# Cross-attention on eight cores: four batches of array-tiled matmuls a head instead of five, and GpSimd sums two more tiles of probabilities

## Chip, cores and metric

One Trainium2 chip, 8 cores, each running the same program on its own share of the queries. The metric is the device time in microseconds of the slowest core. The texts call the engines PE (TensorE), ACT (ScalarE), DVE (VectorE), POOL (GpSimd) and SP (the DMA-issuing SyncE).

## The reference

Grouped-query cross-attention with low-rank additions to every projection, in float32:

```python
def _lora_linear(x, W, A, B): return x @ W + 2.0 * (x @ A @ B)
q = _lora_linear(x, Wq, Aq, Bq)          # x (4, 512, 1024), 32 heads of 32
k = _lora_linear(ctx, Wk, Ak, Bk)        # ctx (4, 1601, 1024), 8 key heads of 32
v = _lora_linear(ctx, Wv, Av, Bv)        # 4 query heads share one key head
attn = softmax(q k^T / sqrt(32))
out = x + _lora_linear(attn v, Wo, Ao, Bo)
```

## The kernel before

Each core takes one batch element and 256 of its 512 queries. It computes queries, keys and values first (to about 125 us), then works through the 8 key heads ("heads" below), each with its 4 query heads, that is 1024 query columns, and 1601 keys in 13 tiles of 128 (the one with 65 rows comes first, `KEY_ORDER`). Every engine has its queue written out by hand; semaphores join them.

A head n has 13 slots t, one for each key tile. In a slot:
- PE issues two second-score matmuls (`second_scores`, L960): keys on partitions, 512 query columns each. They use three PSUM banks in turn, so each waits for the exponential three before it (`exp_done`).
- ACT takes the exponential of each (`exp`, L596) into `probs[:, t]`. It has the row's maximum already inside the matmul, since the negated maxima are stacked as rows of the queries.
- For those maxima PE computes scores ahead of time in the other orientation (`first_scores`, L947), two matmuls a "pair", and DVE reduces each pair to a maximum (`read_pair`, L714). There are 16 pairs a head, 23 pairs ahead of need: one a slot and an extra one in three slots (`EXTRA_PAIRS`). Pairs use two halves of a PSUM buffer, so a pair waits until the one two before it is read.
- When a head's pairs are read, DVE turns the maxima and ACT copies them into the stack of the next head's queries (`stack_max`, L617) at `MAX_SLOTS`, two behind slot 8 and two behind slot 10.

At some slots PE then runs a batch (`batch`) of matmuls whose stationary side is only 32 columns wide, so that four query heads lie side by side in the array. A unit is such a set for one tile: `context_tile` (L974, values times probabilities) or a block of `denominators` (L988, ones times probabilities, which gives the softmax's row sums). To need fewer blocks, some tiles of probabilities are summed before: `RUNS` names three runs. POOL does it in the order of `ADD_ORDER`, by an addition (L451) or, for the tiles of `BY_DMA`, by issuing an accumulating DMA of 512 KB (L449). Tiles 0 and 12 are in no run and have blocks of their own (`SINGLES`). `CONTEXTS` and `BLOCKS` say at which slot each unit is issued; slots from 13 on lie in the next head. In a slot directly behind a batch, the first pair stands ahead of the second scores.

Between heads: behind exponential 3 of head n + 1 ACT copies context and sums out of PSUM (L605), DVE makes reciprocals at slots 4, 5 and 6, POOL multiplies (`divide`, L456) and, once ACT has copied the product's high half (L609, behind exponential 9), subtracts it for the low half (`attn_low`, L460). Both stand among POOL's additions (`DIVIDE_BEHIND`, `LOW_BEHIND`). From slot 8 of head 6 on the pairs have ended and products with Wo (`o_product`, L1007) stand in the slots. SP loads the stacked queries and keys for head n + 3 (L372, L365) when the second scores of head n are done. After the last head come its remaining units, 12 product matmuls, one block, the copy and division, and the rest of the products.

## Time and profile before

| | |
|---|---|
| median of the runs | 330.95 us (330.34 to 363.42, 3 runs) |
| profiled execution, its own time | 330.52 us |
| its span on the slowest core | 328.7 us (cores: 327.0 to 328.7) |
| busy: PE, PE weight loads | 313.7 us, 231.2 us |
| busy: DVE, ACT, POOL | 204.7 us, 189.8 us, 134.6 us |
| granted TensorE clock, mean of a core | 0.995 to 1.000 |

The time is that of the program as the device reports it; the span is from the first to the last instruction of one core in one execution, 1.8 us less here. Busy times of engines overlap. PE's is modelled from issue and counts a matmul that waits in its pipeline.

### The profile page before, as it was taken

The numbers are of one execution on the slowest core, as the hardware profiler recorded it, in microseconds if no ns is written. First come the engines' busy times: TensorE is split into PE (matmuls) and PEld (weight loads), VectorE is DVE, ScalarE is ACT, GpSimd is POOL, SyncE is SP. The second block draws the span as 40 slices with busy tenths as digits, with TensorE's granted clock in tenths as the row PEclk, the third lists the DMA queues.
The fourth block names the chain that finished last, engine by engine and source line by source line (L and its number), as shares of the span: only waits on it lengthen the run. The fifth ranks groups of instructions, "written<-read, shape, count | busy, mean of one in ns | idle before, by whom it ended". The sixth has DMA issues, their size and how long they took to land.

```text
span 328.7 us, 6047 instructions; the slowest of 8 cores (327.0 to 328.7 us)
## 1 busy us (share of the span) xinstructions
PE 313.7 (95%) x2404; PEld 231.2 (70%) x2404; DVE 204.7 (62%) x274; ACT 189.8 (58%) x368; POOL 134.6 (41%) x105
## 2 busy tenths in 40 slices
PE   3999979999999899999999999999999999999995
PEld 2899858999999777665665665666656555666674
DVE  2467796423839997767776676768767675540063
ACT  4464564542822038666776876857856777865610
POOL 2000310210410113575477387466466745746610
PEclk9999999999999999999999999999999999999999
DMA  6999626899475000593891991973995806936734
GB/s 151 307 271 321 198 65 163 289 228 262 162 151 140 0 0 2 109 191 83 158 195 28 174 204 37 191 158 64 177 240 124 162 0 128 198 126 115 143 100 158
DMA packets 22635, 49.07 MB, mean 149 GB/s; under 512 B 2768, under 2 KB 12496, under 8 KB 22608
## 3 DMA queue, kind: packets, MB, share of 16 engines
q1 hardware_dynamic: 18000, 31.92, 34.9%
q0 software_dynamic: 4608, 16.78, 27.7%
q8 instruction: 19, 0.31, 0.4%
q14 instruction: 8, 0.07, 0.1%
HBM read 23.82 MB, written 3.15 MB: 82 GB/s over the span
## 4 chain that ended last, share of the span: by engine, by line
PE 83%; ACT 4%; DVE 4%; DMA 4%; SPq 3%; issue 1%; ACTq 0%
PE first L947 17%; PE bank L960 15%; PE bank L974 15%; PE first L1007 7%; PE first L820 7%; PE bank L988 5%; PE bank L850 4%; PE bank L860 3%; PE first L860 3%; SPq L365 2%; DMA wq_raw<-in_wq 2%; DMA wo_raw_early<-in_wo 2%; ACT probs L596 2%; PE first L850 2%; PE bank L862 2%; PE first L862 1%
## 5 line engine op out<-in xcount | busy, mean ns | idle before, releaser
L714 DVE TENSOR_REDUCE part_max<-first 128x1 f32<-128x804 f32 x128 | 121.7, 987 | 34.0 <-PE first L947 32.6
L596 ACT ACTIVATE probs<-bank 128x512 f32<-128x512 f32 (+1 forms) x208 | 110.2, 599 | 45.8 <-PE bank L960 35.5
L947 PE MATMUL first<-k_stack,q_stack 96*128 96x402 f32 x256 | 74.0, 370 | 1.1 <-DVE part_max L714 0.9
L960 PE MATMUL bank<-q_stack,k_stack 128*128 128x512 f32 (+1 forms) x208 | 72.4, 412 | 2.3 <-ACT probs L596 2.3
L451 POOL TENSOR_TENSOR run_sum<-probs 128x1024 f32<-128x1024 f32 x24 | 59.6, 2485 | 32.9 <-ACT probs L596 32.9
L947 PEld LDWEIGHTS first<-k_stack,q_stack 96*128 96x128 f32 x256 | 42.1, 189 | 27.3 <-DVE part_max L714 15.7
L974 PE MATMUL bank<-probs,values 128*32 128x256 f32 (+1 forms) x832 | 53.2, 384 | 0.0
L960 PEld LDWEIGHTS bank<-q_stack,k_stack 128*128 128x128 f32 (+1 forms) x208 | 38.0, 185 | 15.8 <-ACT probs L596 10.9
L449 POOL DMA_DIRECT2D run_sum<-probs x32 | 27.7, 867 | 40.8 <-DMA run_sum<-probs 30.8
L974 PEld LDWEIGHTS bank<-probs,values 128*32 128x32 f32 (+1 forms) x832 | 23.0, 109 | 23.2 <-ACT probs L596 8.3
L418 POOL TENSOR_TENSOR values<-v_parts 128x256 f32<-128x256 f32 (+1 forms) x13 | 9.6, 743 | 64.0 <-ACT v_parts L535 64.0
L820 PE MATMUL first<-x_parts,chunk 128*128 128x256 f32 x192 | 28.8, 315 | 6.2 <-ACT chunk L484 5.4
L820 PEld LDWEIGHTS first<-x_parts,chunk 128*128 128x128 f32 x192 | 27.6, 221 | 7.1 <-DVE x_parts L651 4.2
L850 PE MATMUL bank<-chunk,wkv 128*128 128x384 f32 (+2 forms) x168 | 28.0, 318 | 1.9 <-DVE chunk L685 1.6
L850 PEld LDWEIGHTS bank<-chunk,wkv 128*128 128x128 f32 x168 | 25.3, 188 | 4.0 <-DVE wkv L696 3.8
L685 DVE TENSOR_TENSOR chunk<-ctx_raw,chunk 128x256 fp32r<-128x256 f32 (+2 forms) x36 | 15.8, 502 | 18.3 <-ACT chunk L515 18.3
L860 PE MATMUL bank<-wkv,chunk 128*128 128x512 f32 (+1 forms) x64 | 23.6, 396 | 0.0
L451 POOL TENSOR_TENSOR run_sum<-run_sum,probs 128x1024 f32<-128x1024 f32 x8 | 19.8, 2480 | 1.1
L425 POOL TENSOR_TENSOR chunk<-ctx_raw,chunk 128x384 fp32r<-128x384 f32 x4 | 4.1, 1016 | 35.9 <-ACT chunk L515 35.9
L862 PE MATMUL bank<-wkv,chunk 128*128 128x256 f32 (+1 forms) x64 | 17.9, 280 | 0.0
L646 DVE TENSOR_TENSOR chunk<-wq_raw,chunk 128x1024 fp32r<-128x1024 f32 (+2 forms) x10 | 10.1, 1012 | 10.6 <-ACT chunk L487 7.4
L515 ACT ACTIVATE chunk<-ctx_raw 128x384 fp32r<-128x384 f32 (+2 forms) x40 | 15.8, 460 | 1.5 <-DMA ctx_raw<-in_ctxT 1.5
(85 smaller groups left out, 330.7 us busy)
## 6 DMA issues: line engine op xcount, KB each, us to landing
run_sum<-probs POOLq DMA_DIRECT2D x32, 512.0 KB, 5.6
k_stack<-keys SPq DMA_DIRECT2D x24, 201.0 KB, 4.2
wq_raw<-in_wq SPq DMA_DIRECT2D x7, 512.0 KB, 7.5
ctx_raw<-in_ctxT SPq DMA_DIRECT2D x16, 192.0 KB, 7.3
q_stack<-q_scr SPq DMA_DIRECT2D x24, 128.0 KB, 4.4
wo_raw<-in_wo SPq DMA_DIRECT2D x5, 512.0 KB, 6.0
wq_raw<-in_wkv SPq DMA_DIRECT2D x8, 256.0 KB, 8.5
ctx_raw<-in_ctxT SPq DMA_DIRECT2D x16, 128.0 KB, 2.7
```

The costliest lines, as they stand in the source:

```text
L449: nc.gpsimd.dma_start(run_sum[:, j, :], probs[:, tile, :], accum_op=ALU.add).then_inc(moved[j], 16)
L451: nc.gpsimd.tensor_tensor(run_sum[:, j, :], probs[:, run[0], :] if i == 1 else run_sum[:, j, :], probs[:, tile, :], ALU.add).then_inc(adde ...
L596: nc.scalar.activation(probs[0:rows, t, h * BANK:(h + 1) * BANK], second[j % NSB][0:rows, :], ACT.Exp, scale=SCALE).then_inc(exp_done, 1)
L714: nc.vector.tensor_reduce(part_max[:, u, half:half + 1], first[:, 2 * half:2 * half + 2, 0:CH], AX.XY, ALU.max).then_inc(first_read, 1)
L820: last = nc.tensor.matmul(q_bank[m // 2][:, m % 2 * QN:(m % 2 + 1) * QN], wq_parts[:, k % WQ_PARTS, wp, m * P:(m + 1) * P], x_parts[:, k, ...
L850: last = nc.tensor.matmul(bank[K_BANKS[c][m]][:, 0:n], wkv[:, k, wp, m * P:(m + 1) * P], x[:, xp, k, 0:n], start=k == 0 and i == 0, stop=k ...
L860: nc.tensor.matmul(target[0:rows, :], x[:, 0, k, t0:t0 + rows], wkv[:, k, :, KV:2 * KV], start=k == 0, stop=k == KT - 1)
L862: last = nc.tensor.matmul(target[0:rows, 0:KV], x[:, 1, k, t0:t0 + rows], wkv[:, k, 0, KV:2 * KV], start=False, stop=k == KT - 1, skip_gro ...
L947: last = nc.tensor.matmul(first[:, c, 0:CH], q_stack[n % NS][0:S3, u * P:(u + 1) * P], k_stack[n % NS][0:S3, c * CH:(c + 1) * CH], start=T ...
L960: nc.tensor.matmul(second[j % NSB][0:rows_of(kt), :], k_stack[n % NS][:, kt * P:kt * P + rows_of(kt)], q_stack[n % NS][:, h * BANK:(h + 1) ...
L974: last = nc.tensor.matmul(context_ps[h * HD:(h + 1) * HD, :], values[0:rows, n, kt, :], probs[0:rows, t, h * QN:(h + 1) * QN], start=t == ...
L1007: nc.tensor.matmul(o_bank[u], attn_parts[:, k, xp, qt * P:(qt + 1) * P], wo_parts[k][:, wp, nn * BANK:(nn + 1) * BANK], start=k == 0 and i ...
```

## The change

The batches behind slots 5, 8, 10, 13 and 16, with 3, 4, 3, 4 and 4 units, become four behind slots 6, 9, 13 and 16, with 4 units each. Tile 0 and tile 12 are put into runs 0 and 2, so a head has 3 blocks instead of 5, all at slot 16, run 0's ahead of the context tile there. POOL does 6 additions and 4 DMAs a head instead of 4 and 4, in a new order: tile 0 directly behind tile 2, tile 9's DMA behind the addition of tile 10, tile 12 at the end. The extra pairs move from slots 1, 6 and 11 to 1, 4 and 7. The division follows tile 6's DMA and the low half tile 8's. The last head keeps its runs and its two single blocks; all of its blocks stand behind its last context tile, and tile 9's DMA behind the addition of tile 10. An exponential that overwrites tile 0 or 12 waits for its addition instead of its block.

```diff
--- before.py
+++ after.py
@@ -64,40 +64,44 @@
 HEAD = 23
 
 KEY_ORDER = (NT - 1, *range(NT - 1))
-EXTRA_PAIRS = (1, 6, 11)
+EXTRA_PAIRS = (1, 4, 7)
 assert NT + len(EXTRA_PAIRS) == PAIRS
-RUNS = ((1, 2, 5, 8), (3, 4, 6, 9), (7, 10, 11))
-SINGLES = (0, 12)
+RUNS = ((1, 2, 0, 5, 8), (3, 4, 6, 9), (7, 10, 11, 12))
 BY_DMA = (5, 6, 8, 9)
-ADD_ORDER = ((0, 2), (1, 4), (0, 5), (1, 6), (0, 8), (1, 9), (2, 10), (2, 11))
+ADD_ORDER = ((0, 2), (0, 0), (0, 5), (1, 4), (1, 6), (0, 8), (2, 10), (1, 9), (2, 11), (2, 12))
 ADDS = sum(t not in BY_DMA for _, t in ADD_ORDER)
 MOVES = [sum(t in BY_DMA for t in r) for r in RUNS]
-SUMMED = {t for r in RUNS for t in r}
-
-
-def added_up_to(tile):
-
-    run = next(j for j, r in enumerate(RUNS) if tile in r)
-    tile = max(tile, RUNS[run][1])
+
+
+LAST_ALONE = (0, 12)
+LAST_RUNS = tuple(tuple(t for t in r if t not in LAST_ALONE) for r in RUNS)
+LAST_ADD_ORDER = ((0, 2), (1, 4), (0, 5), (1, 6), (0, 8), (2, 10), (1, 9), (2, 11))
+LAST_BLOCKS = ((None, 0), (None, 12), (0, None), (1, None), (2, None))
+
+
+def added_up_to(tile, last):
+
+    runs, order = (LAST_RUNS, LAST_ADD_ORDER) if last else (RUNS, ADD_ORDER)
+    run = next(j for j, r in enumerate(runs) if tile in r)
+    if tile == runs[run][0]:
+        tile = runs[run][1]
     if tile in BY_DMA:
-        return "moved", run, 16 * (1 + sum(t in BY_DMA for r, t in ADD_ORDER[:ADD_ORDER.index((run, tile))] if r == run))
-    return "added", run, 1 + sum(t not in BY_DMA for _, t in ADD_ORDER[:ADD_ORDER.index((run, tile))])
-
-
-CONTEXTS = {5: (0, 1, 2), 8: (3, 4, 5, 6), 10: (7, 8), NT: (9, 10, 11), NT + 3: (12,)}
-BLOCKS = {10: ((None, 0),), NT: ((0, None),), NT + 3: ((None, 12), (1, None), (2, None))}
+        return "moved", run, 16 * (1 + sum(t in BY_DMA for r, t in order[:order.index((run, tile))] if r == run))
+    return "added", run, 1 + sum(t not in BY_DMA for _, t in order[:order.index((run, tile))])
+
+
+CONTEXTS = {6: (0, 1, 2, 3), 9: (4, 5, 6, 7), NT: (8, 9, 10, 11), NT + 3: (12,)}
+BLOCKS = {NT + 3: (0, 1, 2)}
 BATCH_SLOTS = {at % NT for at in (*CONTEXTS, *BLOCKS)}
-BLOCK_ORDER = [block for at in sorted(BLOCKS) for block in BLOCKS[at]]
-RUN_BLOCK = {run: i for i, (run, _) in enumerate(BLOCK_ORDER) if run is not None}
-SINGLE_BLOCK = {tile: i for i, (_, tile) in enumerate(BLOCK_ORDER) if tile is not None}
+BLOCK_ORDER = [run for at in sorted(BLOCKS) for run in BLOCKS[at]]
 NB = len(BLOCK_ORDER)
 assert [t for at in sorted(CONTEXTS) for t in CONTEXTS[at]] == list(range(NT))
-assert sorted([*SUMMED, *SINGLES]) == list(range(NT)) and sorted(SINGLE_BLOCK) == sorted(SINGLES)
-assert sorted(RUN_BLOCK) == list(range(len(RUNS)))
+assert sorted(t for r in RUNS for t in r) == list(range(NT)) and sorted(BLOCK_ORDER) == list(range(len(RUNS)))
+assert sorted([*LAST_ALONE, *(t for r in LAST_RUNS for t in r)]) == list(range(NT))
 
 COPY_SLOT = 3
 RECIP_SLOTS = (4, 5, 6)
-DIVIDE_BEHIND, LOW_BEHIND = 5, 9
+DIVIDE_BEHIND, LOW_BEHIND = 6, 8
 HIGH_SLOT = 9
 MAX_SLOTS = (8, 8, 10, 10)
 NSB = 3
@@ -291,7 +295,7 @@
 
         def summed(n, tile):
 
-            how, run, count = added_up_to(tile)
+            how, run, count = added_up_to(tile, n == NKV - 1)
             if how == "moved":
                 return moved[run], n * MOVES[run] * 16 + count
             return added, n * ADDS + count
@@ -438,18 +442,19 @@
                 add_values(i)
 
             def add_tile(n, j, tile):
-                run = RUNS[j]
-                i = run.index(tile)
+                run = (LAST_RUNS if n == NKV - 1 else RUNS)[j]
+                i, rows = run.index(tile), rows_of(KEY_ORDER[tile])
                 if i == 1 and n >= 1:
-                    pool.wait_ge(denom_done, (n - 1) * NB + RUN_BLOCK[j] + 1)
+                    pool.wait_ge(denom_done, (n - 1) * NB + BLOCK_ORDER.index(j) + 1)
                 pool.wait_ge(exp_done, exps(n, tile))
                 if i > 1:
                     pool.wait_ge(*summed(n, run[i - 1]))
                 if tile in BY_DMA:
                     nc.gpsimd.dma_start(run_sum[:, j, :], probs[:, tile, :], accum_op=ALU.add).then_inc(moved[j], 16)
                 else:
-                    nc.gpsimd.tensor_tensor(run_sum[:, j, :], probs[:, run[0], :] if i == 1 else run_sum[:, j, :],
-                                            probs[:, tile, :], ALU.add).then_inc(added, 1)
+                    so_far = probs[:, run[0], :] if i == 1 else run_sum[:, j, :]
+                    nc.gpsimd.tensor_tensor(run_sum[0:rows, j, :], so_far[0:rows], probs[0:rows, tile, :],
+                                            ALU.add).then_inc(added, 1)
 
             def divide(n):
                 pool.wait_ge(recip_done, (n + 1) * len(RECIP_SLOTS))
@@ -461,9 +466,9 @@
                                         ALU.subtract).then_inc(attn_lo, 1)
 
             for n in range(NKV):
-                for i, (j, tile) in enumerate(ADD_ORDER):
+                for i, (j, tile) in enumerate(LAST_ADD_ORDER if n == NKV - 1 else ADD_ORDER):
                     add_tile(n, j, tile)
-                    if (n, i) == (0, 1):
+                    if (n, tile) == (0, 4):
                         add_values(NT - 1)
                     if n >= 1 and tile == DIVIDE_BEHIND:
                         divide(n - 1)
@@ -586,10 +591,7 @@
                 if n >= 1:
 
                     act.wait_ge(context_done, (n - 1) * NT + t + 1)
-                    if t in SUMMED:
-                        act.wait_ge(*summed(n - 1, t))
-                    else:
-                        act.wait_ge(denom_done, (n - 1) * NB + SINGLE_BLOCK[t] + 1)
+                    act.wait_ge(*summed(n - 1, t))
                 for h in range(HALVES):
                     j = n * TILES + t * HALVES + h
                     act.wait_ge(second_ready, j + 1)
@@ -599,7 +601,7 @@
             def copy_context(n):
 
                 act.wait_ge(context_done, (n + 1) * NT)
-                act.wait_ge(denom_done, (n + 1) * NB)
+                act.wait_ge(denom_done, (NKV - 1) * NB + len(LAST_BLOCKS) if n == NKV - 1 else (n + 1) * NB)
                 if n >= 1:
                     act.wait_ge(attn_done, n)
                 nc.scalar.activation(context[:, :, :].rearrange("p c q -> p (c q)"), bank[7], ACT.Copy).then_inc(context_copied, 1)
@@ -976,25 +978,26 @@
                                             skip_group_check=True)
                 last.then_inc(context_done, 1)
 
-            def denominators(n, block):
-                run, tile = block
+            def denominators(n, run, tile=None, stop=False):
                 if run is None:
                     pe.wait_ge(exp_done, exps(n, tile))
                     source, rows = probs[:, tile], rows_of(KEY_ORDER[tile])
                 else:
-                    pe.wait_ge(*summed(n, RUNS[run][-1]))
+                    pe.wait_ge(*summed(n, (LAST_RUNS if n == NKV - 1 else RUNS)[run][-1]))
                     source, rows = run_sum[:, run], P
                 for h in range(GH):
                     last = nc.tensor.matmul(denom_ps[h * HD:(h + 1) * HD, :], ones[0:rows, :],
                                             source[0:rows, h * QN:(h + 1) * QN], start=False,
-                                            stop=block == BLOCK_ORDER[-1], skip_group_check=True)
+                                            stop=stop, skip_group_check=True)
                 last.then_inc(denom_done, 1)
 
             def batch(n, at):
+                for run in BLOCKS.get(at, ())[:1]:
+                    denominators(n, run)
                 for t in CONTEXTS.get(at, ()):
                     context_tile(n, t)
-                for which in BLOCKS.get(at, ()):
-                    denominators(n, which)
+                for run in BLOCKS.get(at, ())[1:]:
+                    denominators(n, run, stop=run == BLOCK_ORDER[-1])
 
             def o_product(u, k):
                 if u == 0:
@@ -1048,11 +1051,11 @@
             batch(NKV - 1, NT)
             for t in CONTEXTS[NT + 3]:
                 context_tile(NKV - 1, t)
-            for which in BLOCKS[NT + 3][:-1]:
-                denominators(NKV - 1, which)
+            for run, tile in LAST_BLOCKS[:-1]:
+                denominators(NKV - 1, run, tile)
             for u in range(UN):
                 o_product(u, O_TILES)
-            denominators(NKV - 1, BLOCKS[NT + 3][-1])
+            denominators(NKV - 1, *LAST_BLOCKS[-1], stop=True)
 
             def o_lora(u):
                 qt, nn = divmod(u, H // BANK)
```

## Rows read from the trace of the kernel before

**Rows 1.** the page's first part: busy us, share of the span, instructions
```profile
PE 313.7 (95%) x2404; PEld 231.2 (70%) x2404; DVE 204.7 (62%) x274; ACT 189.8 (58%) x368; POOL 134.6 (41%) x105
```

**Rows 2.** windows, one head, slot 16 to slot 16: length, busy us
```profile
196.47:219.74 23.27, 22.93 (x203) 14.06 (x203) 16.57 (x22) 16.23 (x33) 14.41 (x11) 1.00 0.70 142
```

**Rows 3.** timeline of PE, 200 to 222 us: start, length, instruction [idle before]
```profile
200.78 1.50 PE L974 MATMUL bank<-probs,values 65*32 65x256 f32 x24
...
202.22 0.64 PE L947 MATMUL first<-k_stack,q_stack 96*128 96x402 f32 x2
...
204.84 0.30 PEld L947 LDWEIGHTS first<-k_stack,q_stack 96*128 96x128 f32 x2 [0.27 <-DVE part_max L714]
...
205.64 1.94 PE L974 MATMUL bank<-probs,values 128*32 128x256 f32 x32
...
207.51 0.64 PE L947 MATMUL first<-k_stack,q_stack 96*128 96x402 f32 x2
...
209.59 1.07 PE L974 MATMUL bank<-probs,values 128*32 128x256 f32 x16
...
214.45 1.50 PE L974 MATMUL bank<-probs,values 128*32 128x256 f32 x24
...
219.74 0.64 PE L974 MATMUL bank<-probs,values 128*32 128x256 f32 x8
...
221.60 0.65 PE L947 MATMUL first<-k_stack,q_stack 96*128 96x402 f32 x2
```

**Rows 4.** timeline of ACT in the same stretch
```profile
203.21 3.14 ACT L596 ACTIVATE probs<-bank 128x512 f32<-128x512 f32 x6 [1.81 <-PE bank L960]
...
206.37 0.85 ACT L617 ACTIVATE q_stack<-neg_max_t 32x256 fp32r<-32x256 f32 x2
...
222.60 2.07 ACT L596 ACTIVATE probs<-bank 128x512 f32<-128x512 f32 x4 [0.21 <-PE bank L960]
```

**Rows 5.** timeline of DVE in the same stretch
```profile
202.89 1.90 DVE L714 TENSOR_REDUCE part_max<-first 128x1 f32<-128x804 f32 x2 [0.65 <-PE first L947]
...
222.42 0.45 DVE L738 STREAM_TRANSPOSE attn<-context 128x256 f32<-128x256 f32 x1 [1.57 <-ACT context L605]
...
222.79 0.96 DVE L714 TENSOR_REDUCE part_max<-first 128x1 f32<-128x804 f32 x1
```

**Rows 6.** timeline of POOL in the same stretch
```profile
202.87 0.87 POOL L449 DMA_DIRECT2D run_sum<-probs  x1
...
208.00 0.86 POOL L449 DMA_DIRECT2D run_sum<-probs  x1 [2.54 <-DMA run_sum<-probs]
...
210.75 0.85 POOL L449 DMA_DIRECT2D run_sum<-probs  x1 [1.88 <-ACT probs L596]
...
211.31 1.06 POOL L460 TENSOR_TENSOR attn_parts<-attn,attn_parts 128x256 fp32r<-128x256 f32 x1
...
212.01 2.70 POOL L451 TENSOR_TENSOR run_sum<-probs 128x1024 f32<-128x1024 f32 x1
...
219.69 2.37 POOL L451 TENSOR_TENSOR run_sum<-probs 128x1024 f32<-128x1024 f32 x1 [2.46 <-ACT probs L596]
```

**Rows 7.** timeline of SP: the first loads for a later head
```profile
213.66 1.90 SPq L372 DMA_DIRECT2D q_stack<-q_scr  x3
```

**Rows 8.** windows, the time of these loads: DMA share last but one
```profile
213.60:220.20 6.60, 6.58 (x60) 4.06 (x62) 4.95 (x6) 4.39 (x9) 4.00 (x3) 1.00 0.91 201
```

**Rows 9.** timeline of PE, last head: the batches and the products behind them
```profile
291.54 0.64 PE L974 MATMUL bank<-probs,values 128*32 128x256 f32 x8
...
295.93 1.50 PE L974 MATMUL bank<-probs,values 65*32 65x256 f32 x24
...
301.02 1.93 PE L974 MATMUL bank<-probs,values 128*32 128x256 f32 x32
...
310.05 1.50 PE L974 MATMUL bank<-probs,values 128*32 128x256 f32 x24
...
313.21 3.04 PE L1007 MATMUL first<-wo_in_keys,attn_parts 128*128 128x512 f32 x12
```

## Prediction

> **What bounds the kernel now.** I read the page first. PE is busy for 95% of the span [rows 1], so it looks like a kernel in which any TensorE work removed is time gained. The window table of one whole head then shows the same from near: 22.93 of 23.27 us on PE, but 16.57 on DVE, 16.23 on ACT and 14.41 on POOL [rows 2]. Busy on PE includes matmuls that sit modelled behind a wait, so the next view is the timeline of PE around the batches. Write a batch by the slot behind which it stands; a head's slot 13 is slot 0 of the next head. The old batches start at 200.78 (slot 5), 205.64 (8), 209.59 (10), 214.45 (13) and 219.74 (16), and PE goes back to scores at 207.51 after the four-unit batch of 205.64 and at 221.60 after that of 219.74 [rows 3]. So four units take 1.86 to 1.87 us. The first batch has three units in 1.44 us (202.22 less 200.78), so a unit is 0.43 us and a batch has 0.15 on top.
>
> Between batches something else sets the pace, and two views tell what.
> - DVE: two reductions take 1.90 us from 202.89, so 0.95 each, and the fourth pair of that stretch starts on PE at 204.84, 0.05 after the second is read [rows 3, 5]. The first reduction begins 0.67 after the batch's end (202.22). The batch follows 0.80 later. A stretch of three slots with an extra pair (four pairs) therefore takes 0.67 + 1.90 + 0.05 + 0.80 = 3.42 us, which is what 202.22 to 205.64 shows. PE's weight load at 204.84 stood 0.27 us for DVE: PE is waiting there, not working.
> - ACT: six exponentials take 3.14 to 3.21 us (0.53 each), and after a batch the first begins 1.0 us after PE has gone back (203.21 against 202.22; 222.60 against 221.60) [rows 3, 4]. A second-score matmul must wait for the exponential three before it. So with N exponentials in a stretch its last second score goes 1.0 + (N - 3) x 0.53 + 0.1 after the batch, and the next batch 0.35 to 0.45 later. For N = 4 this gives 2.1, and 207.51 to 209.59 is 2.08: ACT-bound. For N = 6 it gives 3.1, under the 3.42 of the pairs.
>
> **The change part by part, in a middle head.** I set T = 0 where the batch behind slot 16 starts.
>
> Removed from PE: two denominator blocks, 2 x 0.43 = 0.86 us a head, and one batch with its 0.15 and its switch. Seven heads: 6.0 us of denominators. These are real, but only count if PE is late at that moment, so I walk the four new stretches.
> - Slots 4 to 6 (extra pair at 4). This stretch has the context copy and the reciprocals in it. DVE turns the copied sums at +0.82 (222.42) and begins its first reduction at +1.19 (222.79) [rows 5]. Two reductions end at 1.19 + 1.90 = 3.09, then the fourth pair and the batch at 3.09 + 0.05 + 0.80 = 3.94. With the batch before: 1.86 + 3.94 = 5.80 us.
> - Slots 7 to 9 (extra at 7): four pairs, six exponentials; the pair rule and ACT rule give 3.43. The two copies of the maxima at slot 8 (0.85 us [rows 4]) stand behind the exponential on which the last second score waits, so they fall beside the next batch. 1.87 + 3.43 = 5.30.
> - Slots 10 to 13: four slots, eight exponentials, no extra pair. The second two copies of maxima (0.85) are now in the middle; before, they lay beside the batch behind slot 10. The last second score goes at 1.0 + 5 x 0.53 + 0.85 + 0.1 = 4.6, the batch at 4.9. The pairs would allow less. 1.87 + 4.9 = 6.8. This is where the removed work goes: ACT, not PE, ends last.
> - Slots 14 to 16 (extra at 14): the same work as between 214.45 and 219.74 now, 5.29 from batch to batch [rows 3].
>
> Sum: 5.80 + 5.30 + 6.8 + 5.29 = 23.2 us against 23.27 [rows 2]. The gain is about 0.1 us a head, and I give it 0.3 either way, as the ACT start and the DVE start are read from one stretch. Heads 1 to 6: -0.5, bounds -2.5 to +1.5. Head 6 is taken like the others: there output products stand in PE's queue where the pairs have ended, and ACT splits three rows of Wo, so again PE is not alone. Head 0 has no context copy and no reciprocals in its first slots, so its first batch comes 0.3 earlier than by the walk above: -0.3 (between -0.9, if only the ACT rule holds there, and 0).
>
> **What GpSimd gets.** Six adds a head instead of four. An add takes 2.37 us after idle time and 2.70 when it follows closely; issuing an adding DMA costs 0.87, and the two small operations some 1.05 each [rows 6]. Busy: 6 x 2.4 + 4 x 0.87 + 2 x 1.05 = 20 us of 23.2. It is in order, so the chain matters:
> - The add of tile 2 waits for the first denominator block, now put ahead of context tile 12: T + 0.8 to 3.2. Tile 0 to 5.7. The DMA of tile 5 is issued at 5.8, and lands about 5.13 later (issue 202.87, the one that waits for it goes at 208.00 [rows 6]), 10.9. Tile 4 to 9.1; DMA of 6; divide to 11.1; DMA of 8 at 11.2; the low half waits for ACT's high half behind exponential 9 and ends at 14.3.
> - Exponential 10 ends at about T + 15.0: tile 10 to 17.4, DMA of 9 issued at 17.4, tile 11 to 20.8, tile 12 to 23.4.
> - The next batch of slot 16 starts at 23.2. It needs run 1 (the DMA of tile 9) at 24.1 and run 2 (tile 12) at 24.5. Run 2 is ready with 1.1 us to spare. Run 1 would land at 17.4 + 5.13 = 22.5 alone, 1.6 to spare.
> Behind these waits on GpSimd stands the next head's first add, which can't start before 24.0 anyway. Neither moves the end, if the durations hold; if the cover goes, each us of lateness is a us a head.
>
> New for run 1: the DMA of tile 9 used to be issued at 210.75 [rows 6], ahead of SP's six loads of stacked queries and keys, which begin at 213.66 [rows 7] and keep the DMA engines at a share of 0.91 over 6.6 us, the tail of that DMA included [rows 8]. They wait for slot 12's second scores, by the ACT rule T + 16.9, so they now start just ahead of it. Bounds of its landing: alone 22.5; with all of the loads' remaining work (an estimate: 0.91 x 6.6 = 6.0 us, less 1 for the old DMA's tail and 1.5 done before the new one's data move: 3.5) served first, 26.0. I take 23.4, nearer the first, as the packets of both are interleaved and the loads are limited by their issue for part of the time. So no stall, with 0.7 us to spare.
> The Trainium skill (DMA: Bandwidth & Descriptors, SWDGE vs HWDGE vs iDMA) says that each DMA engine serves its queues in turn, software and hardware queues being different ones. By that rule run 1 would land later than I take; no row of mine shows the split, and that case is the second rival.
>
> **The last head.** Its adds and single blocks are as before, but tile 0 and run 0 are taken at the end, and the DMA of tile 9 follows the add of tile 10. Old batches: 291.54, 295.93, 301.02, 310.05, and at 313.21 the products behind them [rows 9]. A stretch of three slots with products is 301.02 - 295.93 - 1.43 = 3.66 us. New: 291.54 + 1.86 + 3.66 = 297.06; + 1.87 + 3.68 = 302.61; + 1.87 + 4.4 (3.66 and a slot's second scores and product) = 308.88, so 1.2 us earlier than 310.05. Then eight units (8 x 0.43 + 0.15) are done at 312.5 before run 1's block. But exponential 10 ends some 2.0 us after the batch at 302.61 + 1.87, at 306.5; add to 308.9; DMA lands 5.13 later, at 314.1. PE waits 1.6 us, then a block and the switch (0.6): products at 314.7, 1.5 us later than 313.21. All behind it is PE's queue, so this passes to the end in full. If exponential 10 or the landing is 1 us earlier, half of it goes.
>
> **Sum.** 330.52 (the profiled execution, which is 0.43 under the median of the runs, 330.95) - 0.3 (head 0) - 0.5 (heads 1 to 6) + 1.5 (last head) = 331.2 us, and on the scale of the median, 0.4 higher, 331.6 us.
>
> **Rivals.**
> 1. PE is the bound after all. Then each of seven heads gives 0.86 for the blocks plus a batch's 0.15 and its switch (0.3 to 0.5): 1.3 to 1.5, some 9 to 10 us; 321 to 322 us, 323 with the last head's loss. For it: PE is busy in 22.93 of 23.27 us [rows 2]. Against it: the four-slot stretch holds eight exponentials and the copies, and the two-slot one was ACT-bound with four. It decides at that stretch: if it takes 3.9 us rather than 4.9, this rival has won. Chance 0.15.
> The Trainium skill (TensorEngine Tiling (Array Packing), Key Properties) says that a change of tiling mode drains TensorE, and that speaks for fewer batches; the sum by it is this rival's.
> 2. Run 1 comes late at the batch of slot 16, a wait on a DMA in the place of the blocks removed. Price: landing at 25.1 with half of the DMA engines' time, 1.0 us late against 24.1, in the five heads that load a next one: +5, with the last head 336 to 337. If the loads are served first, 26.0, +9.5: 341. It decides at 0.7 us beyond my 23.4. Chance 0.2, of which 0.1 lies above +2%.
> 3. GpSimd's adds slow each other or are slowed (2.70 for each, three between exponential 10 and run 2: 1.0 us later, which just uses its slack; with 3.2 each it would be 1.5 late, +10 us, 341). Chance 0.05.
>
> **How the numbers follow.** Forecast 0.6: 331.6, own range 328.5 to 334.5. Two per cent is 6.6 us, about what a measurement of this kernel can tell from no change: below 324.3 or above 337.6. Below lies 0.13, nearly all of rival 1; above lie 0.1 of rival 2 and, with rival 3 counted half, 0.02: 0.12. Within: 0.75. The range for 8 in 10 reaches into both: 324.5 to 337.5.
>
> **What would show it.** Four batches a head at distances of 5.8, 5.3, 6.8 and 5.3 us; ACT's idle time per head about 7 as now; in the four-slot stretch PE's weight loads waiting for exponentials. No wait of L988 on GpSimd or a DMA in the middle heads, one of over 1 us in the last. It is wrong if the four-slot distance is under 6 us, or if a block waits in each head.

## The result, and the profile after

The changed kernel takes 333.99 us (median of 4 runs, 332.58 to 335.52) against 330.64 us for the kernel before in the same comparison: a ratio of 1.0113, 95% interval 1.0062 to 1.0165. So it is slower by about 1%, inside the forecast "within 2%" and the range, and 2.4 us above the forecast of 331.6. (One of the four runs of the kernel before, 363.42 us, fell in a slower state of the chip, in which cores run at a lower granted clock; the medians count such runs and the ratios, here and below, leave them out.) The profiled execution took 332.58 us, its span is 330.8 us.

The page's first part shows what was moved: PE has 3.8 us less to do than in [rows 1], GpSimd 34 us more. The window table of one head, slot 16 to slot 16, stands against [rows 2]: the head is 23.37 us long in the place of 23.27, although PE is busy for 0.6 us less of it and GpSimd for 4.8 us more.

```profile
PE 309.9 (94%) x2292; PEld 227.7 (69%) x2292; DVE 200.5 (61%) x274; ACT 191.5 (58%) x368; POOL 168.6 (51%) x119
```

```profile
195.86:219.23 23.37, 22.33 (x187) 13.50 (x186) 16.52 (x22) 16.43 (x33) 19.25 (x12) 1.00 0.65 134
```

The timeline of PE in that head, to be read with [rows 3]: a batch at slot 16 (its first block is L989), then at 6, 9, 13 and 16. The distances are 5.76, 5.29, 7.02 and 5.30 us; forecast were 5.80, 5.30, 6.8 and 5.29.

```profile
195.86 0.64 PE L989 MATMUL bank<-run_sum,ones 128*32 128x256 f32 x8
...
201.62 1.94 PE L976 MATMUL bank<-probs,values 65*32 65x256 f32 x32
...
206.91 1.94 PE L976 MATMUL bank<-probs,values 128*32 128x256 f32 x32
...
212.41 0.19 PEld L962 LDWEIGHTS bank<-q_stack,k_stack 128*128 128x128 f32 x1 [0.85 <-ACT probs L598]
...
213.93 1.94 PE L976 MATMUL bank<-probs,values 128*32 128x256 f32 x32
...
219.23 0.64 PE L989 MATMUL bank<-run_sum,ones 128*32 128x256 f32 x8
```

The long distance is the four-slot stretch, 208.78 to 213.93. ACT's timeline in it answers to [rows 4]: the two copies of the maxima now lie between exponentials, and PE's weight load at 212.41 above stood 0.85 us for an exponential.

```profile
209.77 1.08 ACT L598 ACTIVATE probs<-bank 128x512 f32<-128x512 f32 x2 [0.62 <-PE bank L962]
...
210.88 0.85 ACT L619 ACTIVATE q_stack<-neg_max_t 32x256 fp32r<-32x256 f32 x2
...
211.76 3.01 ACT L598 ACTIVATE probs<-bank 128x512 f32<-128x512 f32 x6
```

GpSimd's timeline (beside [rows 6]) has its adding DMA of tile 9 at 213.31 and two additions behind it; the next head's first addition waits for PE's first block, as walked.

```profile
211.00 2.37 POOL L456 TENSOR_TENSOR run_sum<-probs 128x1024 f32<-128x1024 f32 x1 [1.04 <-ACT probs L598]
...
213.31 0.88 POOL L453 DMA_DIRECT2D run_sum<-probs  x1
213.92 5.21 POOL L456 TENSOR_TENSOR run_sum<-run_sum,probs 128x1024 f32<-128x1024 f32 x2
219.98 2.38 POOL L456 TENSOR_TENSOR run_sum<-probs 128x1024 f32<-128x1024 f32 x1 [0.85 <-PE bank L989]
```

What isn't in the forecast of the middle heads is a wait of a denominator block for run 1's DMA. On core 3, head 4, the DMA was issued at 236.61 beside SP's loads (236.24), and the block could go only at 244.39, 7.8 us later; first GpSimd and SP, then PE:

```profile
236.61 0.87 POOL L453 DMA_DIRECT2D run_sum<-probs  x1
```

```profile
236.24 1.26 SPq L376 DMA_DIRECT2D q_stack<-q_scr  x3
```

```profile
242.98 0.61 PE L976 MATMUL bank<-probs,values 128*32 128x256 f32 x8
244.39 1.07 PE L989 MATMUL bank<-run_sum,ones 128*32 128x256 f32 x16 [0.80 <-DMA run_sum<-probs]
```

The last head answers to [rows 9]: its last batch is 0.6 us earlier than 310.05 though this core's last head began 0.5 us later, and the products behind it, at 314.73, are 1.5 us later than 313.21, because run 1's block waited for its DMA (issued at 309.59).

```profile
309.41 2.37 PE L976 MATMUL bank<-probs,values 128*32 128x256 f32 x40
...
314.16 0.64 PE L989 MATMUL bank<-run_sum,ones 128*32 128x256 f32 x8 [1.09 <-DMA run_sum<-probs]
...
314.73 3.06 PE L1010 MATMUL first<-wo_in_keys,attn_parts 128*128 128x512 f32 x12
```

Core 4 of both traces, stage by stage (starts of batches, before and after): to the batch of slot 16 in head 0, 149.97 and 148.78 (-1.2); five periods to head 5, 116.27 and 117.61 (+1.3, of which 0.5 is five times 0.1 and 0.8 waits for run 1); head 6, 25.30 and 25.51 (+0.2); to the last batch, 18.51 and 17.34 (-1.2); from there to the last block, 6.13 and 8.33 (+2.2). Together +1.4, against +1.7 in the spans of this core.

The first of these numbers is not the change's. Head 0 began at 122.85 us before and at 121.87 after on this core, behind code that the change doesn't touch; on core 1 it began 0.8 us later than before, not earlier.

```profile
122.85 0.39 PE L960 MATMUL bank<-q_stack,k_stack 128*65 128x512 f32 x1
```

```profile
121.87 0.39 PE L962 MATMUL bank<-q_stack,k_stack 128*65 128x512 f32 x1
```

From this first second score to the batch of slot 16, head 0 took 27.10 to 27.13 us before and 26.91 to 26.92 after, on all eight cores: -0.2. From the same point to the end of the span, the mean of the eight cores is 206.0 us before and 208.9 after. So the heads and what follows them cost 2.9 us more, and the 2.1 us between the profiled executions (330.52 and 332.58) understate it.

### The profile page after: what moved, and what is told of

Its sections match the earlier page's. It is cut to its first block, busy times and chain, and to the rows that moved or that the text cites. A ratio compares the mean times of both kernels' runs of the same rounds, so it can differ in the third digit from the quotient of the medians.

```text
span 330.8 us, 5851 instructions; the slowest of 8 cores (329.8 to 330.8 us)
## 1 busy us (share of the span) xinstructions
PE 309.9 (94%) x2292; PEld 227.7 (69%) x2292; DVE 200.5 (61%) x274; ACT 191.5 (58%) x368; POOL 168.6 (51%) x119
## 4 chain that ended last, share of the span: by engine, by line
PE 78%; ACT 5%; DVE 5%; DMA 5%; issue 3%; POOL 1%; SPq 0%; ACTq 0%; POOLq 0%
PE first L949 14%; PE bank L976 13%; PE bank L962 12%; PE first L822 7%; PE bank L852 7%; PE first L1010 6%; PE bank L862 4%; DMA run_sum<-probs 4%; PE first L852 3%; PE first L862 3%; ACT probs L598 3%; PE bank L989 2%; DVE part_max L716 2%; PE bank L864 2%; PE first L864 2%
## 5 line engine op out<-in xcount | busy, mean ns | idle before, releaser
L962 PE MATMUL bank<-q_stack,k_stack 128*128 128x512 f32 (+1 forms) x208 | 73.6, 414 | 6.4 <-ACT probs L598 5.9
L456 POOL TENSOR_TENSOR run_sum<-run_sum,probs 128x1024 f32<-128x1024 f32 (+1 forms) x22 | 55.7, 2531 | 2.0
L976 PE MATMUL bank<-probs,values 128*32 128x256 f32 (+1 forms) x832 | 51.2, 382 | 0.0
L976 PEld LDWEIGHTS bank<-probs,values 128*32 128x32 f32 (+1 forms) x832 | 24.6, 110 | 21.6 <-ACT probs L598 6.8
L453 POOL DMA_DIRECT2D run_sum<-probs x32 | 29.0, 906 | 11.2 <-ACT probs L598 6.7
L822 PE MATMUL first<-x_parts,chunk 128*128 128x256 f32 x192 | 27.2, 303 | 5.4 <-ACT chunk L489 5.2
L822 PEld LDWEIGHTS first<-x_parts,chunk 128*128 128x128 f32 x192 | 26.1, 210 | 6.3 <-issue 5.3
L540 ACT ACTIVATE v_parts<-bank 128x512 f32<-128x512 f32 (+1 forms) x8 | 4.8, 600 | 20.9 <-PE bank L864 20.9
```

Source lines behind the costliest of these rows:

```text
L453: nc.gpsimd.dma_start(run_sum[:, j, :], probs[:, tile, :], accum_op=ALU.add).then_inc(moved[j], 16)
L456: nc.gpsimd.tensor_tensor(run_sum[0:rows, j, :], so_far[0:rows], probs[0:rows, tile, :], ALU.add).then_inc(added, 1)
L822: last = nc.tensor.matmul(q_bank[m // 2][:, m % 2 * QN:(m % 2 + 1) * QN], wq_parts[:, k % WQ_PARTS, wp, m * P:(m + 1) * P], x_parts[:, k, ...
L962: nc.tensor.matmul(second[j % NSB][0:rows_of(kt), :], k_stack[n % NS][:, kt * P:kt * P + rows_of(kt)], q_stack[n % NS][:, h * BANK:(h + 1) ...
L976: last = nc.tensor.matmul(context_ps[h * HD:(h + 1) * HD, :], values[0:rows, n, kt, :], probs[0:rows, t, h * QN:(h + 1) * QN], start=t == ...
```

## The experiments

Each ratio is to the kernel before on the same chip, with its 95% interval. Three chips were used: one for e4, e10 and c1, one for e12 and one for the others. In the profiled executions they granted TensorE a mean of 0.96 to 0.98, lower mainly in the first third of the span (0.85 to 0.95 there, 0.98 to 1.00 behind it), and all times are some 5 us longer, the kernel before's too (335.1 to 336.8 us). The "period" is the distance from one batch of slot 16 to the next, from the PE timelines of all 8 cores, heads 1 to 5 (the row "before" is from the trace that the prediction was made from); a "wait" is what the distance from slot 16 to the following batch has above its minimum.

| kernel | batches, blocks | ratio (interval) | period, median | waits |
|---|---|---|---|---|
| before | 5, 5 | 1 | 23.25 | none |
| after_again | 4, 3 | 1.0128 (1.0103 to 1.0152) | 23.39 | 0 to 0.8, mean 0.2 |
| e6_regroup_only | 4, 5 | 1.0205 (1.0179 to 1.0231) | 24.22 | none |
| e5_five_batches | 5, 3 | 1.0002 (0.9977 to 1.0028) | 22.82 | 0.3 in each, up to 1.7 |
| e7_half_adds (leaves out half of two additions) | 5, 3 | 0.9833 (0.9799 to 0.9868) | 22.45 | none |
| e8_tile12_alone | 5, 4 | 0.9963 (0.9940 to 0.9987) | 22.88 | 0 to 0.2 in head 0, then none |
| e10_divide_on_dve | 5, 3 | 1.0009 (0.9991 to 1.0027) | 22.84 | as e5 |
| c1_before_divide_on_dve | 5, 5 | 1.0007 (0.9993 to 1.0022) | 23.24 | none |
| e12_combined | 5, 3 | 0.9857 (0.9833 to 0.9881) | 22.45 | three of 0.1 to 0.2 |
| e1_copies_at_9 | 4, 3 | 1.0129 (1.0088 to 1.0169) | 24.03 | 0.5 to 2.7 |
| e2_dma9_first | 4, 3 | 1.0009 (0.9988 to 1.0030) | 23.36 | 0.5 in head 0, 0.2 and 0.4 in head 5 |
| e3_copies_and_dma9 | 4, 3 | 0.9965 (0.9948 to 0.9982) | 22.77 | 1.2 to 1.3 in head 0, 0.5 to 1.0 in head 5 |
| e4_late_loads | 4, 3 | 1.0042 (1.0025 to 1.0059) | 23.36 | none |

**The change taken apart: regrouping and blocks.** The changed kernel once more:

> The changed kernel once more, beside the others of this group on one chip. Both theories: a ratio of 1.008 to 1.016 to the kernel before. Batches 5.8, 5.3, 7.0 and 5.3 us apart, and in heads 0 to 4 on some cores a wait of up to 1 us for run 1's DMA.

It came as expected, 1.0128. Then the four batches alone, with the blocks left on PE; from the kernel before:

```diff
-CONTEXTS = {5: (0, 1, 2), 8: (3, 4, 5, 6), 10: (7, 8), NT: (9, 10, 11), NT + 3: (12,)}
-BLOCKS = {10: ((None, 0),), NT: ((0, None),), ...
-EXTRA_PAIRS = (1, 6, 11)
+CONTEXTS = {6: (0, 1, 2, 3), 9: (4, 5, 6, 7), NT: (8, 9, 10, 11), NT + 3: (12,)}
+BLOCKS = {9: ((None, 0),), NT: ((0, None),), ...
+EXTRA_PAIRS = (1, 4, 7)
```

> The kernel before with the four batches and the extra pairs of the change alone: GpSimd's work and the five blocks stay as they were (tile 0's block behind slot 9, run 0's behind 13). Theory A: the period is that of the change plus two blocks, 23.35 + 0.86 = 24.2 us, seven heads, 337 us, ratio 1.02. Rival B (regrouping itself is a gain, since one batch's switch goes, and GpSimd eats it): a period at or under 23.3 us, ratio 1.00 or below.

The period is 24.22 us, the ratio 1.0205: regrouping costs 0.97 us a head, and rival B is out. The timeline of its PE shows where: batch to batch 5.28 (183.28 to 188.56), then 7.46 for the four-slot stretch with a batch of five units.

```profile
183.28 1.94 PE L974 MATMUL bank<-probs,values 65*32 65x256 f32 x32
...
188.56 1.93 PE L974 MATMUL bank<-probs,values 128*32 128x256 f32 x32
...
196.02 1.93 PE L974 MATMUL bank<-probs,values 128*32 128x256 f32 x32
```

The other half of the change alone, the three blocks with the old batches; from the changed kernel:

```diff
-EXTRA_PAIRS = (1, 4, 7)
+EXTRA_PAIRS = (1, 6, 11)
-CONTEXTS = {6: (0, 1, 2, 3), 9: (4, 5, 6, 7), NT: (8, 9, 10, 11), NT + 3: (12,)}
+CONTEXTS = {5: (0, 1, 2), 8: (3, 4, 5, 6), 10: (7, 8), NT: (9, 10, 11), NT + 3: (12,)}
-ADD_ORDER = (... (0, 8), (2, 10), (1, 9), (2, 11), (2, 12))
+ADD_ORDER = (... (0, 8), (1, 9), (2, 10), (2, 11), (2, 12))     # LAST_ADD_ORDER too
```

> The three blocks a head and GpSimd's two more additions kept, but the old five batches (slots 5, 8, 10, 13, 16 with 3, 4, 2, 3, 4 units), the old extra pairs, and tile 9's DMA ahead of tile 10's addition. Theory A (the blocks' time is really saved, the regrouping costs as much because ACT sets the four-slot stretch): the head period falls from 23.27 by 2 x 0.43 to 22.4 us, seven heads, 324.5 to 326 us, ratio 0.983. Rival B (GpSimd's longer queue costs the time): GpSimd is busy 20 of 22.4 us, run 2 comes late at slot 16 in each head, the period stays at 23.2 or more, ratio 1.00 or above.

The ratio is rival B's, 1.0002. The median period, 22.82, lies between the two theories, but it hides the long waits: the mean is 23.15. Its batches are as close as theory A has them, but a block waits at slot 16 in every head. On core 4, in one of the heads with a long wait, two additions in GpSimd's timeline fill the time to 224.2, and PE's block goes at 224.27, 1.2 us after it could:

```profile
216.50 2.69 POOL L456 TENSOR_TENSOR run_sum<-probs 128x1024 f32<-128x1024 f32 x1
219.34 4.88 POOL L456 TENSOR_TENSOR run_sum<-run_sum,probs 128x1024 f32<-128x1024 f32 x2
```

```profile
222.43 0.64 PE L989 MATMUL bank<-run_sum,ones 128*32 128x256 f32 x8
224.27 0.64 PE L989 MATMUL bank<-run_sum,ones 128*32 128x256 f32 x8 [1.21 <-POOL run_sum L456]
```

**Is it GpSimd's time?** Its two new additions halved, so this kernel leaves out a part of the sums and is a probe only; from e5_five_batches:

```diff
+ cols = QC // 2 if tile in (0, 12) else QC
- nc.gpsimd.tensor_tensor(run_sum[0:rows, j, :], so_far[0:rows], probs[0:rows, tile, :], ...
+ nc.gpsimd.tensor_tensor(run_sum[0:rows, j, 0:cols], so_far[0:rows, 0:cols], probs[0:rows, tile, 0:cols], ...
```

> The five-batch kernel with three blocks (label e5_five_batches), but GpSimd's additions of tiles 0 and 12 cover only the first half of the 1024 columns: every instruction, wait and order stays, 2.4 us of GpSimd's work a head goes, and the sums of half of the queries lack these two tiles. If GpSimd's queue ate the blocks' time there, the waits for tile 12's addition at slot 16 (0.3 us in each head, 1.2 to 1.6 in some) go and the period is 22.4 us: ratio 0.983. Rival: if the missing gain has another cause (the clock, ACT), the ratio stays at 1.000.

0.9833, and a period of 22.45 us on every core: the two blocks are worth 0.80 us a head (0.86 was forecast), once GpSimd is in time. One addition fewer in the place of two halves; from e5_five_batches, in short:

```diff
-RUNS = ((1, 2, 0, 5, 8), (3, 4, 6, 9), (7, 10, 11, 12))
+RUNS = ((1, 2, 0, 5, 8), (3, 4, 6, 9), (7, 10, 11))            # (2, 12) out of ADD_ORDER
-BLOCKS: run 0, run 1, run 2
+BLOCKS: run 0, tile 12 by itself, run 1, run 2
```

> Five batches, GpSimd adds tile 0 but tile 12 is a block of its own again (four blocks a head), tile 9's DMA ahead of tile 10's addition. Theory A with GpSimd's price: PE pays one block, 0.43 us, and GpSimd's chain to slot 16 is 2.4 us shorter, so nothing waits: period 22.84 against 23.27 us, seven heads, -3 us, ratio 0.991. Rival B (GpSimd is already late with one addition more): ratio 1.000.

The period was met (22.88 for 22.84), the ratio wasn't: 0.9963. I had counted seven such heads; the period holds for heads 1 to 5, head 6 took 25.4 to 26.5 us where it takes 25.3 before, and the last block comes 6.58 us behind the last batch, 6.13 before.

**Which part of GpSimd's queue?** Two of its small operations to DVE, from e5_five_batches, and the same from the kernel before as a control:

```diff
-     if n >= 1 and tile == DIVIDE_BEHIND: divide(n - 1)        # GpSimd
-     if n >= 1 and tile == LOW_BEHIND: attn_low(n - 1)
+     if n >= 1 and t == 8: divide_on_dve(n - 1)                # DVE, behind the pairs of slot t
+     if n >= 1 and t == 10: attn_low_on_dve(n - 1)
```

> The five-batch kernel with three blocks (label e5_five_batches), with the division and the low half of each head done by DVE (behind its pairs of slots 8 and 10) in the place of GpSimd. Nothing is left out. If GpSimd's in-order queue eats the blocks' time, taking 2.1 us a head from it acts like the halved additions: period 22.45 in heads 1 to 5, ratio 0.983 to 0.987. Rival 1: run 2's chain behind exponential 10 alone is what is late, and earlier work is not; then the waits stay (22.8 and more), ratio 1.000. Rival 2: DVE's two operations (0.42 us each in the last head) land ahead of pairs and lengthen those stretches: period up by as much as 0.8, ratio 1.00.

> A control: the kernel before, with the division and the low half on DVE as in e10_divide_on_dve and nothing else. GpSimd is not on its path, and DVE stands idle there, so the ratio is 1.000; if DVE's operations delay pairs, up to 0.8 us a head, 1.015; a gain would say that GpSimd was on the path already before the change.

The control is at 1.0007: DVE has room for them. But e10 is at 1.0009, the number of my first rival, though not its mechanism: it is not run 2's chain alone that is late, but a wait that stands ahead of it. GpSimd's timeline shows it: the time set free in the middle turned into a wait. It stands 3.02 us ahead of tile 9's DMA until tile 6's, issued at 188.56, has landed, and the additions of tiles 10, 11 and 12 are queued behind it.

```profile
188.56 0.87 POOL L453 DMA_DIRECT2D run_sum<-probs  x1 [0.55 <-POOL run_sum L456]
189.82 0.86 POOL L453 DMA_DIRECT2D run_sum<-probs  x1 [0.39 <-issue]
193.71 0.86 POOL L453 DMA_DIRECT2D run_sum<-probs  x1 [3.02 <-DMA run_sum<-probs]
194.27 2.72 POOL L456 TENSOR_TENSOR run_sum<-probs 128x1024 f32<-128x1024 f32 x1
197.13 4.91 POOL L456 TENSOR_TENSOR run_sum<-run_sum,probs 128x1024 f32<-128x1024 f32 x2
```

The same wait stands in e5_five_batches, in the head shown above. Its GpSimd is through with the low half at 213.45 and exponential 10 is done at 213.62, but tile 9's DMA goes at 215.89, when tile 6's, issued at 209.55, has landed (215.35; the releaser printed, ACT, had long been done), and tile 10's addition starts only behind it, at 216.50:

```profile
212.55 1.07 ACT L598 ACTIVATE probs<-bank 128x512 f32<-128x512 f32 x2
```

```profile
212.73 0.72 POOL L465 TENSOR_TENSOR attn_parts<-attn,attn_parts 128x256 fp32r<-128x256 f32 x1 [0.71 <-ACT attn_parts L611]
215.89 0.88 POOL L453 DMA_DIRECT2D run_sum<-probs  x1 [2.44 <-ACT probs L598]
```

So the next kernel puts tile 9's DMA behind tile 10's addition again, as in the change, and keeps it apart from SP's loads. From e10_divide_on_dve:

```diff
-ADD_ORDER = (... (0, 8), (1, 9), (2, 10), (2, 11), (2, 12))
+ADD_ORDER = (... (0, 8), (2, 10), (1, 9), (2, 11), (2, 12))     # the last head's stays
-     sp.wait_ge(second_ready, (n + 1) * TILES)
+     sp.wait_ge(second_ready, (n + 1) * TILES + 4)
```

> Five batches, three blocks a head, division and low half on DVE as in e10_divide_on_dve, but tile 9's DMA behind tile 10's addition again in heads 0 to 6 (ahead of it in the last), and SP's loads for a later head two slots later. In e10_divide_on_dve GpSimd stood 3.0 us ahead of tile 9's DMA for tile 6's DMA to land, with the additions of tiles 10, 11 and 12 queued behind. Theory D (GpSimd's in-order queue, blocked by that wait, is the bound there): now tile 10's addition runs through that wait, run 2 is ready 1 us or more ahead of its block, run 1 lands before the loads begin; period 22.45 in heads 1 to 5 and 22.5 in head 0, ratio 0.982 to 0.986. Rival: the loads or the adding DMAs still come late, period 22.8 with scattered waits, ratio 0.995 to 1.000.

0.9857, and a period of 22.45 us: 330.03 us on a chip where the kernel before takes 335.14. It does all of the change's additions. The ratio belongs to the set of moves. A kernel with the new order and the later loads but with the division and low half left on GpSimd was not run, and by the rows of e5_five_batches above those two operations were done before exponential 10, so moving them may have given nothing. The order and the loads were not separated with five batches either. The kernel's GpSimd starts tile 10's addition at 189.40, when the exponential is there, and waits for PE at the head's end:

```profile
186.05 0.86 POOL L453 DMA_DIRECT2D run_sum<-probs  x1 [0.41 <-issue]
189.40 2.39 POOL L456 TENSOR_TENSOR run_sum<-probs 128x1024 f32<-128x1024 f32 x1 [2.49 <-ACT probs L594]
191.73 0.87 POOL L453 DMA_DIRECT2D run_sum<-probs  x1
192.33 5.22 POOL L456 TENSOR_TENSOR run_sum<-run_sum,probs 128x1024 f32<-128x1024 f32 x2
197.96 2.37 POOL L456 TENSOR_TENSOR run_sum<-probs 128x1024 f32<-128x1024 f32 x1 [0.40 <-PE bank L989]
```

**The changed kernel's own two costs.** First the four-slot stretch; from the changed kernel:

```diff
-MAX_SLOTS = (8, 8, 10, 10)
+MAX_SLOTS = (8, 8, 9, 9)
```

> The changed kernel with one thing moved: ACT's second two copies of the maxima stand behind exponential 9 instead of 10. Theory A (ACT sets the four-slot stretch): that distance falls from 7.0 to 6.2 to 6.4 us; but tile 9's DMA is issued as late as before against a batch that now comes 0.6 us earlier, so the waits for run 1 rise to 0.3 to 1.3 us in heads 0 to 4: 330.6 + 3.5 - 4 + 2 = 332, ratio 1.004. Rival C (pairs or PE set it): the distance stays 7.0, ratio 1.012.

The stretch's distance fell from 7.02 to 6.41 us (core 1: 190.74 to 197.15), and rival C is out.

```profile
190.74 1.93 PE L976 MATMUL bank<-probs,values 128*32 128x256 f32 x32
197.15 1.93 PE L976 MATMUL bank<-probs,values 128*32 128x256 f32 x32
```

The ratio stayed at 1.0129, which I had put at 1.004: the waits for run 1 grew by more than the stretch gave. Core 7's waits, "who waited for whom: us in total, times, longest":

```profile
PEld bank L989 <- DMA run_sum<-probs: 10.6, 6, 2.3
```

Then the order of the DMA alone, both together, and the loads alone:

```diff
-ADD_ORDER, LAST_ADD_ORDER = ... (2, 10), (1, 9) ...             # e2
+ADD_ORDER, LAST_ADD_ORDER = ... (1, 9), (2, 10) ...
```

> The changed kernel with one thing moved: tile 9's DMA ahead of tile 10's addition, in all heads, the last too. Theory A: the waits of a denominator block for that DMA go, about 1.2 us over heads 0 to 4 and 1.1 to 1.6 us in the last head; period of the others unchanged at 23.35 us; ratio 1.005 in the place of 1.012. Rival B (GpSimd's queue bounds each head): the wait turns into one for tile 12's addition, as that chain starts later by an issue; ratio stays at 1.012.

> The changed kernel with ACT's second two copies of the maxima behind exponential 9 in the place of 10, and tile 9's DMA ahead of tile 10's addition in all heads. Theory A (ACT's eight exponentials and two copies set the four-slot stretch): that distance falls from 7.0 by the copies' 0.85 to 6.2 us, the waits for run 1 go, the last head's 1.1 to 1.6 us too; 334 - 6 - 1 - 1.5 = 325.5 us, ratio 0.985. Rival C (PE's own work or the pairs set that stretch): it stays at 7.0, and only the waits go, 331.5 us, ratio 1.003.

```diff
-     sp.wait_ge(second_ready, (n + 1) * TILES)                  # e4
+     sp.wait_ge(second_ready, (n + 1) * TILES + 8)
```

> The changed kernel with one thing moved: SP's six loads of a later head's queries and keys start four slots later (behind slot 3's second scores of the next head), so that they no longer run beside run 1's DMA. If the wait for run 1 in heads 0 to 4 comes from sharing the DMA engines with these loads, it goes: periods 23.35 in all of heads 1 to 5, ratio 1.008 to 1.009 in the place of 1.012, the last head's 1.1 to 1.6 us stays. Rival: it comes from the late issue alone or from the adding DMAs before it; periods stay as scattered as they were (23.3 to 24.5), ratio 1.012.

e2: the waits for run 1's DMA go; head 0 keeps a wait of 0.5, now for an addition of GpSimd, and two cores have one of 0.2 and 0.4 in head 5. The ratio is 1.0009, better than I had said by 1.4 us (0.4% of 335). e3: distance 6.41 and period 22.77 with almost no waits, but 0.9965 and not 0.985. I had taken the copies' full 0.85 for seven heads; 0.6 came, in five, in part since the copies and the high half now make ACT start the stretch later (1.14 us after the batch's end on core 1, 0.99 in the change). Head 0's block waits 1.2 us, and head 6 grew to 26.0 to 26.5 us (25.5 in the change), of which 0.5 to 1.0 is a wait of head 5's block for its addition. Even so the four batches stay 0.3 us a head above the five (22.77 against 22.45): the place of the copies is two thirds of what regrouping costs, and the last third was not taken apart. e4: periods of 23.33 to 23.38 on all cores but one value of 23.50, so the wait for run 1 comes from sharing the DMA engines with SP's loads and not from the late issue alone; it takes both, as e2 removes it by the earlier issue. Its ratio, 1.0042, is lower than the waits removed account for: they are 1.0 us a core in after_again's trace and 1.2 in the change's (1.8 on the worst core of each), and the ratio fell by 2.9 us, with the two kernels measured on different chips. e2's ratio fell by 4.0 us, of which 1.0 of waits and 1.3 in the last head are seen. The rest of both stays open.

## Why the prediction came out as it did

- **What bounds a head.** The two rules, four pairs on DVE and eight exponentials on ACT, gave all four distances within 0.04 us but one. The four-slot stretch was put at 6.8 and is 7.02: a term too small by 0.2. The last second score went 4.83 us after the batch's end and not 4.6 (213.61 against 208.78), since the last slot's pair stands between the last second scores (213.25). The sum also took 0.3 from there to the batch where its own rule says 0.35 to 0.45; it was 0.32. With it the middle heads' term, -0.5 for six, was +0.1 each: +0.5 for heads 1 to 5, and +0.2 for head 6.
- **Blocks and regrouping.** The two-by-two of kernels shows both terms of the walk apart: regrouping +0.97 a head with five blocks; the blocks -0.86 with four batches (24.22 to 23.36), -0.80 with five once GpSimd is in time (23.25 to 22.45, e7). "This is where the removed work goes" is right in sum, but loosely said: the blocks' time is saved in full, and the regrouping costs as much again, 0.6 of it by the copies' place in the four-slot stretch. Rival 1 (PE is the bound) fails at its own point: the four-slot distance is 7.0 and not 5.8.
- **Run 1's landing** is the step that missed. I took no stall, at 6.0 us from issue to landing with 0.7 to spare; it took up to 7.8, and a block waited 0 to 1.2 us in heads 0 to 4. I had put my value near the lone landing though the loads were in the queue. This is rival 2 by its mechanism, at a quarter of its price: a mean of 0.24 us a head, not 1.0. The Trainium skill (DMA: Bandwidth & Descriptors, SWDGE vs HWDGE vs iDMA) has the engines serve the queues in turn; e4_late_loads agrees that they share, as the waits of up to 0.8 us in after_again go when the loads are moved. The prediction had noted that by this rule run 1 would land later than it assumed, and so it did.
- **The last head.** Batch 1.2 us earlier: measured 1.2. Products 1.5 us later in all: on core 2 314.73 where I wrote 314.7, on a head that began 0.5 later, so 1.0 by itself. e2_dma9_first takes 1.3 us from it (8.3 to 7.0 us from the last batch to the last block). So the forecast's +1.5 was too high by 0.5, which hid part of the waits that it left out.
- **Head 0** gave -0.2 on every core, for -0.3. The -1.2 at its batch on core 4 came to 1.0 from work ahead of the heads.
- **GpSimd's chain** ran as walked (tile 9's DMA at T + 17.45 for T + 17.4, run 2 in time). That was right for the change, with 23.4 us a head. At 22.4 us a head, with tile 9's DMA ahead of tile 10's addition, run 2 came late (e5, and e7 by its absence); but e12 does all six additions in 22.45, so it was the order of the queue and its wait more than the amount of work. Rival 3 is something else (longer additions): in e5 they took the same 2.4 to 2.7 us.
- **The sum.** The forecast put the heads and what follows at +0.7 us (-0.3, -0.5 and +1.5); by the traces it is +2.9. The missing 2.2 are mostly two terms: the waits for run 1 (1.2, put at nothing) and the four-slot stretch (heads 1 to 6: +0.7 for -0.5), against a last head taken 0.5 too dear. That the profiled execution is only 1.4 above the forecast on its own scale (332.58 against 331.2) is in part luck, by what happened ahead of the heads. So "about no change" held by its main reason, the four-slot stretch; the sign came out too, but mostly not by the term that was to bring it: of the 2.9 the last head gave 1.0, and heads 1 to 6 gave 1.9.
- **The median** is 1.4 us above the profiled execution, and the four runs scatter by 2.9 us where three of the kernel before's four lie within 1.2. The waits on a shared DMA differ from core to core in both traces and would do this. The granted clock may have a part: in the longest run (335.52 us) one core took 333.7 us at 0.985, the others at most 332.1 at 0.995 or more. Neither is shown.

## What to carry to other kernels

Work taken off the busiest engine pays only where nothing else ends last between two of its stops, so write the schedule as distances between those stops, with one rule an engine, and price an edit in each distance; a regrouping can cost what the removed work gives. Price what the receiving engine's in-order queue does too: here the additions moved to GpSimd were free at 23.4 us a head, and at 22.4 they cost the whole gain in one order of its queue, and nothing in another, with two small operations and the loads moved as well. Taking other work from it gave nothing as long as a wait stood ahead of the late chain. Price a DMA with every transfer that is in the air beside it: run 1's had 1.6 us to spare by its lone landing, and the loads beside it took up to 2.7.

## What the runs showed of the hardware

- An adding DMA of 512 KB with none of SP's loads beside it let its waiter go 5.13 us after its issue [rows 6], and 7.8 us after it in the slowest case beside SP's six loads (core 3, head 4 of the changed kernel), with 0.4 us between its issue and the first load's.
- GpSimd's additions are slower where DVE runs operations with two SBUF inputs: the two of tiles 11 and 12 take 6.14 us in head 6 of the changed kernel, where DVE splits rows of Wo, and 5.21 in other heads. The Trainium skill (GPSIMD Engine Reference, Key points) says that GpSimd contends with such DVE instructions for SBUF; the trace agrees, at 0.47 us an addition, but no run took DVE's work away to test it. In e3_copies_and_dma9 the two took 6.54.

```profile
284.54 6.14 POOL L456 TENSOR_TENSOR run_sum<-run_sum,probs 128x1024 f32<-128x1024 f32 x2
```
- An addition of 65 partitions takes as long as one of 128 (2.38 us), and one of half the columns 1.28:

```profile
199.14 2.38 POOL L456 TENSOR_TENSOR run_sum<-run_sum,probs 65x1024 f32<-65x1024 f32 x1
```

```profile
178.14 1.28 POOL L457 TENSOR_TENSOR run_sum<-run_sum,probs 65x512 f32<-65x512 f32 x1
```
